# Regrouping the feed-forward units of a transformer block, with transposed maxima and a second copy of the third norm made by matmul

**Profile.** One profiled execution on the slowest core, in us unless ns is written; L12 is line 12 of the kernel. 1 busy time (PEld: TensorE's weight loads), 2 busy tenths in 40 slices (PEclk: granted clock), 3 DMA queues, 4 the chain that ended last, 5 costly groups with the idle time before them and its releaser, 6 DMA issues.

```text
span 127.2 us, 3163 instructions; the slowest of 8 cores (126.8 to 127.2 us)
## 1 busy us (share of the span) xinstructions
PE 120.6 (95%) x1345; PEld 88.9 (70%) x1345; DVE 60.7 (48%) x166; ACT 42.4 (33%) x97; POOL 8.2 (6%) x19
## 2 busy tenths in 40 slices
PE   5869999999999999999999999999999999999990
PEld 1356765668576865688788888788886987878860
DVE  5770258304736519768597875460447220230111
ACT  4030621264244140436666656272311021111010
POOL 0570000000001000100000000030003000000000
PEclk9999999999999999999999999999999999999999
DMA  3999994000299995079500000000000000001001
GB/s 104 162 237 231 209 260 65 5 0 5 51 306 260 274 235 124 0 155 215 199 0 5 0 5 5 0 0 5 0 0 0 5 0 0 0 0 50 0 0 45
DMA packets 5551, 10.23 MB, mean 80 GB/s; under 512 B 1116, under 2 KB 4514, under 8 KB 5154
## 3 DMA queue, kind: packets, MB, share of 16 engines
q1 hardware_dynamic: 5266, 9.88, 32.8%
q10 hardware_dynamic: 272, 0.15, 0.4%
HBM read 9.74 MB, written 0.29 MB: 79 GB/s over the span
## 4 chain that ended last, share of the span: by engine, by line
PE 50%; issue 35%; DVE 5%; DMA 5%; POOL 2%; SPq 1%; POOLq 0%
PE ps L508 9%; PE ps L316 9%; PE ps L531 8%; PE ps L307 5%; DMA wkq_s<-in_wkq 5%; PE ps L324 4%; PE ps L518 3%; PE ps L378 2%; DVE mx L868 2%; PE ps L437 2%; PE ps L491 2%; PE ps L341 2%; DVE mx L880 2%; POOL rstd L1057 1%; PE ps L375 1%
## 5 line engine op out<-in xcount | busy, mean ns | idle before, releaser
L743 ACT ACTIVATE probs<-ps 125x672 f32<-125x672 f32 (+2 forms) x28 | 19.0, 702 | 16.9 <-PE ps L406 9.0
L880 DVE TENSOR_REDUCE mx<-ps 112x1 f32<-112x375 f32 x40 | 19.5, 541 | 5.5 <-PE ps L387 5.4
L508 PEld LDWEIGHTS ps<-hT,w_s 128*128 128x128 f32 x128 | 17.7, 192 | 1.5 <-issue 0.6
L508 PE MATMUL ps<-hT,w_s 128*128 128x112 f32 (+1 forms) x128 | 18.6, 296 | 0.0
L387 PE MATMUL ps<-k2T,q2T 32*112 32x375 f32 x80 | 15.1, 503 | 0.0
L938 DVE SCALAR_TENSOR_TENSOR uT<-ps,b_s,gl 128x112 f32<-128x112 f32 (+1 forms) x16 | 5.1, 357 | 18.9 <-ACT gl L759 18.9
L759 ACT ACTIVATE gl<-ps,b_s 128x112 f32<-128x112 f32 (+1 forms) x16 | 5.2, 374 | 26.7 <-PE ps L518 26.7
L406 PE MATMUL ps<-q2T,k2T 32*125 32x112 f32 x240 | 14.0, 272 | 0.0
L406 PEld LDWEIGHTS ps<-q2T,k2T 32*125 32x125 f32 x240 | 13.2, 183 | 0.0
L531 PE MATMUL ps<-w_s,uT 128*112 128x320 f32 x40 | 12.2, 444 | 0.0
L1057 POOL TENSOR_TENSOR rstd<-var_eps,neghalf 112x1 f32<-112x1 f32 x6 | 3.5, 577 | 88.9 <-DVE var_eps L826 88.9
(11 more groups left out here) (92 smaller groups left out, 144.8 us busy)
## 6 DMA issues: line engine op xcount, KB each, us to landing
w_s<-in_w SPq DMA_DIRECT2D x1, 2560.0 KB, 12.2
w_s<-in_w SPq DMA_DIRECT2D x1, 1600.0 KB, 9.3
w_s<-in_w SPq DMA_DIRECT2D x2, 640.0 KB, 16.1
wkq_s<-in_wkq SPq DMA_DIRECT2D x2, 320.0 KB, 6.8
wvo_s<-in_wvo SPq DMA_DIRECT2D x1, 640.0 KB
wqo_s<-in_wqo SPq DMA_DIRECT2D x2, 320.0 KB
ctxT<-in_ctx_t SPq DMA_DIRECT2D x2, 187.5 KB, 8.0
wkv_s<-in_wkv SPq DMA_DIRECT2D x1, 320.0 KB, 9.2
```

The source lines that it names most:

```text
L508: pe.matmul(ps[:, psum.bank(use) + half, j * w:j * w + w], w1_s[:, kt, half * F + 128 * (2 * i + j):half * F + 128 * (2 * i + j) + 128], h ...
L743: psum.empty(act.activation(probs[0:keys, slot_of(name), 2 * half:2 * half + 2, 0:width], ps[0:keys, 2 * half:2 * half + 2, 0:width], ACT. ...
L880: psum.empty(dve.tensor_reduce(mx[:, maxima_of(f"tm1{k // 2}"), r, k % 2:k % 2 + 1], ps[0:N, psum.bank(use), 0:J], AX.X, ALU.max), use)
```

**Old kernel.**

- time, median of 2 runs: 129.3 us (129.17 to 129.44)
- profiled execution: 129.29 us, span 127.2 us
- TensorE busy (PE): 120.6 us, 95% of the span
- VectorE busy (DVE): 60.7 us, 48%
- ScalarE busy (ACT): 42.4 us, 33%
- chain that ended last: PE / issue / DVE / DMA: 50% / 35% / 5% / 5%
- one feed_down behind the last norm turn (L531, x4): 1.24 us
- idle of TensorE put down to an engine or DMA: 1.5 us warm-up, 1.0 us first weights, 0.7 us z of the norms, 0.2 us probs

**Reference program.**

```python
h1 = _ln(x, n1_g, n1_b)
x = _attn(h1, h1, q1, k1, v1, o1_w, o1_b, heads) + x
h2 = _ln(x, n2_g, n2_b)
x = _attn(h2, context, q2, k2, v2, o2_w, o2_b, heads) + x
h3 = _ln(x, n3_g, n3_b)
proj = h3 @ ff_w1 + ff_b1            # 320 -> 2 x 1280
a, g = jnp.split(proj, 2, axis=-1)
ff = a * jax.nn.gelu(g, approximate=False) @ ff_w2 + ff_b2
return ff + x
```

**Modification.** The units become f00 and f01 for member 0, fd2, fd3 and fd4 for both, f10 and f11 for member 1. A unit's 64-row products can be issued as a part of their own (2), and f01 is split in three. In the third norm VectorE writes z once, and TensorE makes the second copy of the last 64 features by a matmul with the identity. `max_turn` uses `transpose` instead of a matmul. The warm-up matmuls between the first norms are more and shorter.

```diff
-    ("f01", "Fa", "pc8 n20"), ("tb11", "b2", "s9b"), ("tc11", "b0", "ta11"), ("f02", "Fb", "f00"), ("o11", "b1", "pc9"),
-    ("acc0", "b3", "s9b"), ("n21", "b2", "tb11"), ("fd3", "Fa", "f01"), ("fd4", "Fb", "f02"), ("f10", "Fa", "fd3"),
-    ("acc1", "b0", "tc11"), ("f11", "Fb", "fd4"), ("f12", "Fa", "f10"),
+    ("f01", "Fa", "pc8 n20"), ("tb11", "b2", "s9b"), ("tc11", "b0", "ta11"), ("o11", "b1", "pc9"), ("acc0", "b3", "s9b"),
+    ("n21", "b2", "tb11"), ("fd2", "Fb", "f00"), ("fd3", "Fa", "f01"), ("fd4", "Fb", "fd2"), ("f10", "Fa", "fd3"),
+    ("f11", "Fb", "fd4"), ("acc1", "b0", "tc11"),
...
-FEEDS = [("f00", 0, (0,)), ("f01", 1, (0,)), ("f02", 2, (0,)), ("fd3", 3, (0, 1)), ("fd4", 4, (0, 1)),
-         ("f10", 0, (1,)), ("f11", 1, (1,)), ("f12", 2, (1,))]
+FEEDS = [("f00", 0, (0,)), ("f01", 1, (0,)), ("fd2", 2, (0, 1)), ("fd3", 3, (0, 1)), ("fd4", 4, (0, 1)),
+         ("f10", 0, (1,)), ("f11", 1, (1,))]
...
-                    for kt, r in enumerate((128, 128, 128) if n == 2 else ROWS):
+                    for kt, r in enumerate(ROWS):
+                        if n == 2 and kt == KT - 1:
+
+                            pe.matmul(ps[64:128, psum.bank(use), kt * N:kt * N + N], z[:, b, 128 * kt:D], eye[0:N, 0:N],
+                                      start=True, stop=True)
                         mm = pe.transpose(ps[0:r, psum.bank(use), kt * N:kt * N + N], z[:, b, 128 * kt:128 * kt + r], eye[0:N, 0:N])
...
-                    pe.matmul(ps[:, psum.bank(use), 0:N], mx[:, maxima_of(use)].rearrange("p r c -> p (r c)"), eye[0:N, 0:N],
-                              start=True, stop=True).then_inc(psum.filled[KEY[use]], 1)
+                    psum.fill(pe.transpose(ps[:, psum.bank(use), 0:N], mx[:, maxima_of(use)].rearrange("p r c -> p (r c)"),
+                                           eye[0:N, 0:N]), use)
...
                 keep_busy(10)
+                keep_busy(1, 256)
                 pe.wait_ge(const_loaded, 32)
                 norm_turn(0, 0)
-                keep_busy(1)
+                keep_busy(3, 256)
                 norm_turn(0, 1)
-                keep_busy(1)
+                keep_busy(4, 256)
...
                 feed_up("f01", (1,))
                 heads_return(1, 1)
-                feed_up("f02", (0,))
+                feed_up("f01", (2,))
                 project_out(1, 1)
-                feed_up("f02", (1,))
                 pe.wait_ge(w2_loaded, 32)
                 feed_down(0, 0, first=True)
+                feed_down(0, 1)
                 norm_turn(2, 1)
-                feed_down(0, 1)
-                feed_up("fd3", fresh=1)
+                feed_up("fd2", fresh=1)
+                feed_up("fd3")
                 feed_up("fd4")
                 feed_down(0, 2)
+                feed_up("f10")
                 feed_down(0, 3)
-                feed_up("f10")
+                feed_up("f11")
                 feed_down(0, 4, last=True)
-                feed_down(1, 3, first=True)
-                feed_up("f11")
+                feed_down(1, 2, first=True)
+                feed_down(1, 3)
                 feed_down(1, 4)
-                feed_up("f12")
                 feed_down(1, 0)
-                feed_down(1, 1)
-                feed_down(1, 2, last=True)
+                feed_down(1, 1, last=True)
...
                 def norm_scale(n, b):
                     dve.wait_ge(rstd_done, PB * n + b + 1)
-                    if n == 2:
-
-                        dve.tensor_scalar(z[:, b, D:TWICE], xs[n][:, b, 256:D], mv[:, b, 0:1], rstd[:, b:b + 1],
-                                          ALU.subtract, ALU.mult)
                     dve.tensor_scalar(z[:, b, 0:D], xs[n][:, b, :], mv[:, b, 0:1], rstd[:, b:b + 1],
                                       ALU.subtract, ALU.mult).then_inc(z_done, 1)
```

More of the change, by code:

```diff
@@ L174, in build @@
         var_eps, rstd = sbt("var_eps", [N, PB]), sbt("rstd", [N, PB])
-        z = sbt("z", [N, PB, TWICE])
+        z = sbt("z", [N, PB, D])
         hT = sbt("hT", [128, KT, T])
@@ L268, in _, with keep_busy @@
             def _(pe):
-                def keep_busy(count):
+                def keep_busy(count, columns=512):
                     for _ in range(count):
-                        pe.matmul(ps[:, 5, 0:512], warm[:, 0:128], warm[:], start=True, stop=True)
+                        pe.matmul(ps[:, 5, 0:columns], warm[:, 0:128], warm[:, 0:columns], start=True, stop=True)
                 def norm_turn(n, b):
@@ L493, in project_queries, with feed_up @@
                     psum.fill(mm, use)
-                def feed_up(use, parts=(0, 1), fresh=None):
+                def feed_up(use, parts=(0, 1, 2), fresh=None):
                     i, members = next((i, members) for name, i, members in FEEDS if name == use)
@@ L503, in feed_up @@
                     for j in parts:
+                        if j == 2:
+                            continue
                         for kt in range(2):
@@ L510, in feed_up @@
                                           start=kt == 0 and j == 0, stop=False)
-                    if 1 in parts:
+                    if 2 in parts:
                         if fresh is not None:
@@ L1041, in _ @@
                 norm_scale(2, 1)
-                gate("f02")
                 norm_columns(2, 1)
+                gate("fd2")
                 gate("fd3")
@@ L1046, in _ @@
                 gate("f10")
+                gate("f11")
                 add_out(0)
-                gate("f11")
-                gate("f12")
                 add_out(1)
```

**Effect.** The edit cost 1.1% of the run time.

The changed kernel took 130.77 us (median of 11 runs) against 129.38 us of the kernel before: ratio 1.011, 95% interval 1.0087 to 1.0133. On a second chip it was 1.0098 (1.0079 to 1.0117). The forecast was 129.0 us.

A forecast was written before the change was run, and what follows sets the result against it. TensorE, busy 95% of the span, was taken to bound the kernel. Units -0.8, maxima -0.8, third norm +0.4 and idle +0.9 gave -0.3 us, so 129.0 us, range 128.1 to 129.8 us.

The forecast's parts named there:

- the copy by matmul: Third norm: the small z write (0.31 us) leaves VectorE; TensorE's two-instruction matmul per member, about 0.2 us each, adds 0.4 us.
- the regrouped units: Feed-forward: two single units (f02, f12) become one double, about 0.8 us less, against 0.9 us of new idle time.
- the maxima: Seven turns in `max_turn`: one instruction each instead of two, 0.12 us less per turn, about 0.8 us less.
- 0.8 us of work saved: Feed-forward: two single units at 4.80 us become one double at 3.99 us, about 0.8 us less TensorE time.
- 0.9 us of new idle time: Lost cover around member 1's norm turn: 0.2 to 0.3 us ahead, 0.6 us behind, about 0.1 us ahead of the projection.
- The 0.6 us behind the turn: Turn, copy and first column take about 1.1 us, TensorE working half: 0.6 us idle, which feed_down(0, 1) covered before.
- the cover ahead of it: Between residual sum and norm turn, two down products fill 2.4 of 2.6 us, leaving 0.2 to 0.3 us idle.
- The warm-up lies in a wait: nothing: Warm-up matmuls at the start: they lie in a wait for the first weights, so they change nothing.
- The rival named in the forecast: Cross attention: other engines set the pace and swallow the maxima's gain, new idle time stays, 129.8 us; no separate chance given.

**Why the prediction was wrong.**

The forecast was 0.3 us less; the kernel took 1.2 to 1.4 us more. It lost 0.68 us to the copy by matmul, 0.56 us to the regrouped units and 0.5 us or more to a packet of instructions that is fetched around the output store, and it gained 0.53 us from the maxima. All but the packet lie in TensorE's time from the first projection to the last product, called the stretch below: 116.63 us against 115.92 us.

- **The copy by matmul, +0.68 us instead of +0.2.** The forecast priced the two instructions of the copying matmul at about 0.2 us for each member, 0.4 us in all, and set against it the 0.2 us of the small VectorE write that falls away in member 1's wait. The step that failed is that it priced the instructions alone and left out the gaps around them. Three transposes in a row have run through in 0.51 us, and their weight loads follow each other without a gap. With the matmul between them, the weight loader stands idle for 0.14 us ahead of the matmul and for 0.15 us behind it, and from the start of the turn to the first columns it takes 1.00 us instead of 0.55 us. That is 0.45 us for member 0, and for member 1 as much less the 0.22 us of the write. With the copy given back to VectorE alone, the stretch fell to 115.95 us and the time to 129.87 us; with the matmul moved behind the transposes, one such gap fewer, the stretch fell by 0.23 us over both members. Why the weight load is held back is not shown. It is not the change from transpose to matmul alone: in the kernel before, the weight loads of a down product follow those of the three transposes without a gap (0.30 us from 97.93 us, then from 98.18 us). The copying matmul is also the one instruction of the turn that writes PSUM partitions 64 to 128 alone, and no run separates the two.
- **The regrouped units, +0.56 us instead of +0.3.** The forecast had 0.8 us of work saved against 0.9 us of new idle time, and 0.2 us more of idle time where the small write stays. That one double is 0.8 us less work than two singles was right: in the changed kernel a single takes 2.49 us from start to start (112.24 to 114.73 us) and a double 4.18 us. The idle time, with the copy back on VectorE, is 1.4 us instead of 1.1: TensorE waits 0.69 us for z and 0.58 us for the first columns, and its weight loads 0.20 us ahead of the projection, against some 0.1 us before. The 0.6 us behind the turn was right. The step that failed is the cover ahead of it: the down products were to fill 2.4 of the 2.6 us from the residual sum to the turn, but they start 0.2 us before the sum and so end 0.47 us before the turn, not 0.2 to 0.3. With the eight units put back alone, both waits are gone and the time was 129.45 us.
- **The maxima, -0.53 us instead of -0.8.** One instruction each, as forecast. But the forecast let all seven turns pay, at 0.12 us each. Four of them give 0.13 to 0.16 us, a little more than that; three give nothing, because the next instruction starts no earlier. At two of these three the recorded events show what it waits for, a result of ScalarE and one of VectorE (0.14 and 0.11 us of idle time). With maxima and warm-up alone changed, the stretch was 115.39 us and the time 129.03 us.
- **"The warm-up lies in a wait: nothing"** was right for TensorE's start and wrong for the end. The sum of the changes left TensorE with an instruction count (1324 pairs of weight load and matmul) at which the last 16 KB packet of instructions is fetched around the output store. With five warm-up pairs fewer the packet was gone and the time less the longest span of the cores was 2.0 to 2.1 us in every run; with four pairs more in a kernel without it, the packet came, and this rose from between 2.1 and 2.3 us to between 2.2 and 3.3 us. That the packet has a cost is shown. Its size is less sharp. With the old warm-up, which has the same stretch and no late packet, the kernel took 130.15 us against 130.61 and 130.77 us, so 0.5 to 0.6 us less, not all on one chip. Taken against the kernel before on the same chip (130.15 against 129.63 us, 130.61 against 129.32 us) it is 0.8 us.

The Trainium skill's page "Runtime: NRT & Kernel Launch", section "Instruction fetch mechanics", says that instructions are fetched in blocks of 16 KiB and that crossing a boundary is "mostly hidden". The trace agrees on the size (16,384 bytes) and for the packets ahead of the end: in the kernel before, the last came 8.7 to 9.0 us ahead of the output, and the time less the longest span was 1.9 to 2.2 us. For a packet at the end the measurement differs: where it came 1.6 to 1.9 us ahead of the last output packet the output landed 0.8 to 0.9 us later, and where it came behind it the time outgrew the longest span by up to 3.8 us instead of 2.

The rival named in the forecast, that the maxima's gain would be swallowed by other engines' pace and 129.8 us result, was right for three of the seven turns and no more: two thirds of the gain were kept. The rest of the miss is the gaps around the copying matmul, the longer wait ahead of the turn and the packet.

**What to carry to other kernels.**

Work that fills a wait ahead of the last dependent step is worth the wait and not only its own duration: folding it into a cheaper double behind that step saved 0.8 us and opened 1.4 us of waits. A matmul put between transposes costs more than its own instructions: read from a trace how far apart the instructions start. What an instruction less is worth depends on whether the next one is ready. And when a small edit changes the time without changing the busiest engine's stretch, look at where the last instruction packet falls against the last store; a few instructions more or less elsewhere move it.

**What the runs showed of the hardware.**

Where two transposes are followed by the two instructions of the copying matmul and these by a transpose again, each of the three groups starts 0.34 us behind the one before (97.01, 97.35, 97.69 us), with 0.14 to 0.15 us between their weight loads, while three transposes in a row have run through in 0.51 us. Where an instruction fetch came 1.6 to 1.9 us ahead of the last output packet, the output took 2.4 and 2.5 us to land instead of 1.6; where it came behind that packet, the time was up to 3.8 us more than the longest span of a core, instead of about 2. And TensorE's stretch was the same to 0.02 us on all eight cores of the changed kernel while their spans differed by 1.6 us, from 127.3 to 128.9 us: starts (7.76 to 8.68 us) and ends differ, not the work.
